# Folded weights and a turned refinement matrix, made behind the second linear layer and copied by ScalarE

### What does this kernel compute?

```python
def reference(x, adj, ...):
    # L0: largest eigenvalue of adj scales the graph filter; attention over 4 heads; MLP
    lam_max = eigvalsh(L)[-1] + 1e-8
    L_norm = 2.0 * L / lam_max - eye(N)
    ...
    m = gelu(x2 @ W1 + b1) @ W2 + b2
    # L1: agg = A_hat @ x, linear, batch norm, relu, linear (the second linear layer), batch norm
    agg = einsum('nm,bmd->bnd', A_hat, features)
    h = relu(_batchnorm(agg @ W1.T + b1, g1, be1)); out = _batchnorm(h @ W2.T + b2, g2, be2)
    # L2: attention with one head, then the refinement along the graph
    refined = attn @ V @ Wo + bo + x            # V = x @ Wv + bv, so V @ Wo = x @ (Wv Wo) + bv Wo
    delta = gamma * (einsum('nm,bmd->bnd', adj, refined) - refined)
    out = refined + delta * is_parent           # = G @ refined
    # L3: two graph layers and four LSTMs
    h = relu(adj @ (x @ Wg0 + bg0)); h = relu(adj @ (h @ Wg1 + bg1)); ...
```

### What does the change do?

The product for the MLP's bias stays behind the last squaring. The other folded weights and the turned G are made by TensorE behind the last chunk of `mm2`, in banks 3 and 0, and copied by ScalarE behind its last `aff` piece, ahead of `z`. G is written into the tile GT and turned in place through bank 0; BvSpread lies in bvo. VectorE no longer copies the turned G and the folded weights.

```diff
--- before.py
+++ after.py
@@ -319,6 +319,7 @@
         cs = sb("cs", [P, 1])
         Wvo = sb("Wvo", [P, D])
         bvo = sb("bvo", [P, D])
+        G, BvSpread = GT, bvo
         AggBias = sb("AggBias", [P, N])
         bl = sb("bl", [P, SKIP * GATES])
         eps = sb("eps", [P, 2 * J])
@@ -372,9 +373,7 @@
 
             Yt = [sb(f"Yt{i}", [P, 2, J, D], scope=sp_) for i in range(2)]
             Ah = sb("Ah", [P, J, N], scope=sp_)
-            G = sb("G", [P, J, N], scope=sp_)
             prod = sb("prod", [P, J, N], scope=sp_)
-            BvSpread = sb("BvSpread", [P, P], scope=sp_)
         PTs = [sb(f"PTs{i}", [P, J, HEADS, N], scope=sa) for i in range(2)]
 
         def tiles(name, dt=F32):
@@ -429,6 +428,7 @@
         Ob, Hb = bank[6], bank[7]
 
         C = bank[4:4 + OWN]
+        Fold, TurnedG = bank[3], bank[0]
         Tot, Turned = Wb
 
 
@@ -437,7 +437,7 @@
         s_adj, s_const, s_eye = sem("s_adj"), sem("s_const"), sem("s_eye")
         s_sq, s_sqe, s_part, s_tot = sem("s_sq"), sem("s_sqe"), sem("s_part"), sem("s_tot")
         s_upper = sem("s_upper")
-        s_deg, s_turned, s_read = sem("s_deg"), sem("s_turned"), sem("s_read")
+        s_deg, s_read = sem("s_deg"), sem("s_read")
 
         s_mats, POWER, NORM, AHAT, REFINE = sem("s_mats"), J, {}, 0, 0
         for n_, k in enumerate(NORMALISED):
@@ -445,9 +445,10 @@
         AHAT, REFINE = NORM[NORMALISED[0]] + 1, NORM[NORMALISED[0]] + 2
         SCALE = NORM[NORMALISED[-1]] + 1
 
-        TURN_AH, TURN_G = NORMALISED[0] + 2, NORMALISED[1] + 2
-        SQUARED = [[(J + 1) * k + m + 1 + (k >= TURN_AH) + (k >= TURN_G) for m in range(J + 1)]
-                   for k in range(SQUARINGS)]
+        TURN_AH = NORMALISED[0] + 2
+        SQUARED = [[(J + 1) * k + m + 1 + (k >= TURN_AH) for m in range(J + 1)] for k in range(SQUARINGS)]
+
+        FOLD_B1, FOLD_REST, FOLD_G = 1, 2, 3
         s_wc, s_xt = sem("s_wc"), [sem(f"s_xt{i}") for i in range(len(XT_GROUPS) - 1)]
         pre = sems("pre", ["wc", "y", "u", "yt", "U", "wm", "fold"])
         xin_in = [sem(f"xin_in{i}") for i in range(RING)]
@@ -865,6 +866,12 @@
 
             for a_, z_ in PIECES:
                 aff(a_, z_)
+            a.wait_ge(pre["fold"], FOLD_REST)
+            a.activation(Wvo[:], Fold[:, 0:P], ACT.Copy)
+            a.activation(bvo[:], Fold[:, P:2 * P], ACT.Copy)
+            a.activation(AggBias[:], Fold[:, N:2 * N], ACT.Copy, scale=col["L3_gnn_bg0"][:, 0:1])
+            a.wait_ge(pre["fold"], FOLD_G)
+            a.activation(GT[:], TurnedG[:].rearrange("p (j n) -> p j n", j=J), ACT.Copy)
             a.wait_ge(bnorm, SC_O)
 
             def z(b):
@@ -930,21 +937,25 @@
         def _(pt):
             pt.wait_ge(s_eye, 8)
 
-            def turn_matrix(bk, m):
+            def turn_matrix(bk, m, done):
                 for c in range(J):
                     for j in range(J):
                         mm = pt.transpose(bk[:, c * N + j * P:c * N + (j + 1) * P], m[:, j, c * P:(c + 1) * P], ident[:])
-                mm.then_inc(s_sq, 1)
+                mm.then_inc(done, 1)
+
+            def folded_bias():
+
+                for c in range(HC):
+                    mm = pt.matmul(Pb[1][:, N + c:N + c + 1], W1[:, c * P:(c + 1) * P], col["L0_gnn_b2"][:],
+                                   start=True, stop=True)
+                mm.then_inc(pre["fold"], 1)
 
             def folded_weights():
 
-                pt.matmul(Pb[1][:, 0:P], w["L2_gnn_WvT"][:], w["L2_gnn_Wo"][:], start=True, stop=True)
-                pt.matmul(Pb[1][:, P:2 * P], BvSpread[:], w["L2_gnn_Wo"][:], start=True, stop=True)
-                for c in range(HC):
-                    pt.matmul(Pb[1][:, N + c:N + c + 1], W1[:, c * P:(c + 1) * P], col["L0_gnn_b2"][:],
-                              start=True, stop=True)
+                pt.matmul(Fold[:, 0:P], w["L2_gnn_WvT"][:], w["L2_gnn_Wo"][:], start=True, stop=True)
+                pt.matmul(Fold[:, P:2 * P], BvSpread[:], w["L2_gnn_Wo"][:], start=True, stop=True)
                 for c in range(J):
-                    mm = pt.matmul(Pb[0][:, 0:N], ones[:], A_T[:, c, :], start=(c == 0), stop=(c == J - 1))
+                    mm = pt.matmul(Fold[:, N:2 * N], ones[:], A_T[:, c, :], start=(c == 0), stop=(c == J - 1))
                 mm.then_inc(pre["fold"], 1)
 
             def times_wc(k, between=None, late=False):
@@ -992,11 +1003,7 @@
                 src = Pw[k % 2]
                 if k == TURN_AH:
                     pt.wait_ge(s_mats, AHAT)
-                    turn_matrix(Turned, Ah)
-                if k == TURN_G:
-                    pt.wait_ge(s_mats, REFINE)
-                    pt.wait_ge(s_turned, 1)
-                    turn_matrix(Turned, G)
+                    turn_matrix(Turned, Ah, s_sq)
                 if k:
                     pt.wait_ge(s_sqe, k)
                 bk = (Sb, Pb)[k % 2]
@@ -1020,7 +1027,7 @@
                 multiply(*pre_turn(k), between=lower, late=k in NORMALISED)
 
             pt.wait_ge(s_sqe, SQUARINGS)
-            folded_weights()
+            folded_bias()
             total(REDUCTIONS - 1, Tot[:, 0:2], part[:, REDUCTIONS - 1, :])
 
             def product(bk, lhs, rhs, n_=P):
@@ -1222,7 +1229,9 @@
             x(1)
             for c in range(NCH):
                 mm2(c, c % 2)
-
+            folded_weights()
+            pt.wait_ge(B_["ev"], NCH - 1)
+            turn_matrix(TurnedG, G, pre["fold"])
 
             def later_x(b):
 
@@ -1426,19 +1435,14 @@
             def scaled_transpose():
                 d.wait_ge(s_sq, SQUARED[TURN_AH][0] - 1)
                 for j in range(J):
-                    e = d.tensor_scalar(AhT[:, j, :], Turned[:, j * N:(j + 1) * N],
-                                        deg[:, 4 * J + j:4 * J + j + 1], None, ALU.mult)
-                    chain(e) if j < J - 1 else e.then_inc(s_turned, 1)
-
-            def transposed_refinement():
-                d.wait_ge(s_sq, SQUARED[TURN_G][0] - 1)
-                chain(d.tensor_copy(GT[:], Turned[:].rearrange("p (j n) -> p j n", j=J)))
+                    chain(d.tensor_scalar(AhT[:, j, :], Turned[:, j * N:(j + 1) * N],
+                                          deg[:, 4 * J + j:4 * J + j + 1], None, ALU.mult))
 
 
             degrees()
             masks()
             chain.sync()
-            others = [(normalised_adjacency, refinement), (scaled_transpose,), (transposed_refinement,)]
+            others = [(normalised_adjacency, refinement), (scaled_transpose,), ()]
             for n_, k in enumerate(NORMALISED):
                 r = n_ + 1
                 d.wait_ge(s_sqe, k)
@@ -1468,11 +1472,8 @@
 
             def folded():
 
-                d.wait_ge(pre["fold"], 1)
-                chain(d.tensor_copy(Wvo[:], Pb[1][:, 0:P]))
-                chain(d.tensor_copy(bvo[:], Pb[1][:, P:2 * P]))
+                d.wait_ge(pre["fold"], FOLD_B1)
                 chain(d.tensor_tensor(b1g[:], col["L0_gnn_b1"][:], Pb[1][:, N:N + HC], ALU.subtract))
-                chain(d.tensor_scalar(AggBias[:], Pb[0][:, 0:N], col["L3_gnn_bg0"][:, 0:1], None, ALU.mult))
 
             def stats(k, u, done):
                 for j in range(J):
```

### What did one profiled run look like?

How to read it: one execution, slowest core, us unless ns; L and a number is a source line. 1 busy time by engine, 2 the same in 40 slices (tenths; PEclk the granted TensorE clock), 3 DMA queues, 4 the chain that set the end, 5 groups by cost and what they waited for, 6 DMA issues and landing times.

```text
span 577.2 us, 13313 instructions; the slowest of 8 cores (572.0 to 577.2 us)
## 1 busy us (share of the span) xinstructions
PE 535.6 (93%) x3987; PEld 433.5 (75%) x3987; DVE 403.4 (70%) x1688; ACT 418.6 (73%) x1184; POOL 259.5 (45%) x520
## 2 busy tenths in 40 slices
PE   4999999889999999999999999999997797999996
PEld 4899987668778768878878778777775544896895
DVE  5422566669879979979978988987868444474466
ACT  2544497788798798888888889789772792437674
POOL 1321463346765665665665554764576000420112
PEclk9999999999999999999999999999999798799999
DMA  8940000011011011011011010010000000001001
GB/s 256 332 143 1 1 3 2 1 37 39 2 39 38 2 38 39 2 37 39 2 39 38 1 39 1 2 38 2 2 1 1 1 1 0 2 27 47 1 1 38
DMA packets 14359, 19.23 MB, mean 33 GB/s; under 512 B 976, under 2 KB 10832, under 8 KB 13648
## 3 DMA queue, kind: packets, MB, share of 16 engines
q1 hardware_dynamic: 14288, 18.38, 10.4%
HBM read 17.33 MB, written 1.05 MB: 32 GB/s over the span
## 4 chain that ended last, share of the span: by engine, by line
PE 64%; ACT 11%; DVE 10%; issue 9%; POOL 5%; POOLq 0%; DVEq 0%; ACTq 0%
PE bank L1207 5%; PE bank L975 5%; PE bank L1086 5%; ACT Ex L787 5%; PE bank L1319 5%; PE bank L1077 4%; PE bank L1007 4%; PE bank L1041 4%; PE bank L1134 4%; PE bank L1028 3%; PE bank L1145 3%; PE bank L1180 3%; PE bank L1104 2%; PE bank L960 2%; PE bank L1033 2%
## 5 line engine op out<-in xcount | busy, mean ns | idle before, releaser
L787 ACT ACTIVATE Ex<-bank,nmax 128x256 f32<-128x256 f32 x256 | 119.2, 487 | 25.3 <-DVE nmax L1530 25.3
L1530 DVE CUSTOM_DVE_ANT_0 bank<-bank,MaskBias 128x256 f32<-128x256 f32 x256 | 100.6, 455 | 24.8 <-PE bank L1077 24.4
L618 POOL TENSOR_TENSOR rs<-ve,nhalf 128x2 f32<-128x2 f32 x104 | 73.5, 707 | 8.2
L1086 PE MATMUL bank<-ident,Ex 128*128 128x128 f32 x512 | 70.2, 274 | 2.7 <-ACT Ex L787 2.7
L800 ACT ACTIVATE PTs<-bank 128x512 f32<-128x512 f32 x128 | 70.8, 649 | 0.9 <-PE bank L1086 0.8
L1086 PEld LDWEIGHTS bank<-ident,Ex 128*128 128x128 f32 x512 | 58.9, 141 | 10.3 <-ACT Ex L787 6.0
L617 POOL TENSOR_TENSOR ve<-mv,eps 128x2 f32<-128x2 f32 x104 | 20.8, 200 | 92.2 <-DVE mv L1482 92.2
L787 ACT ACTIVATION_READ_ACCUMULATOR Ex<-bank,nmax 128x1 f32 x256 | 56.2, 219 | 0.0
L1479 DVE BATCH_NORM_STATS2 bn<-bank 128x6 f32<-128x128 f32 x144 | 35.4, 287 | 18.6 <-PE bank L1116 6.3
L605 POOL TENSOR_TENSOR Hall<-first,Yt 128x512 f32<-128x512 f32 x16 | 20.6, 1286 | 48.0 <-ACT Yt L734 48.0
L628 POOL TENSOR_TENSOR rs<-ve,nhalf 128x2 f32<-128x2 f32 x32 | 22.9, 715 | 36.7 <-DVE ve L1504 36.7
(11 more groups left out here) (253 smaller groups left out, 1349.1 us busy)
## 6 DMA issues: line engine op xcount, KB each, us to landing
Tring<-in_xT SPq DMA_DIRECT2D x16, 256.0 KB, 3.0
Xring<-in_x SPq DMA_DIRECT2D x16, 256.0 KB, 3.5
Hall<-in_xT SPq DMA_DIRECT2D x1, 2048.0 KB, 19.1
weights<-in_weights SPq DMA_DIRECT2D x1, 1152.0 KB, 11.5
Hall<-in_xT SPq DMA_DIRECT2D x1, 1024.0 KB, 13.4
Wih<-in_L_gnn_WihT SPq DMA_DIRECT2D x1, 1024.0 KB, 20.8
Whh<-in_L_gnn_WhhT SPq DMA_DIRECT2D x1, 1024.0 KB, 23.2
Hall<-in_xT SPq DMA_DIRECT2D x1, 768.0 KB, 8.5
```

Of the source, the lines that this page charges most:

```text
L618: return g.tensor_tensor(out_, tmp, nhalf[:, 0:n_], ALU.pow)
L787: e = a.activation(Ex[h][:, j, :], Hd[h][:, j * N:(j + 1) * N], ACT.Exp, scale=-1.0, bias=nmax[:, h, j:j + 1], accum_out=rsum[par][:, j, h ...
L1086: mm = pt.transpose(Hd[h][:, k * N + j * P:k * N + (j + 1) * P], Ex[h][:, j, k * P:(k + 1) * P], ident[:])
L1530: e = d.tensor_tensor_reduce(o, o, MaskBias[:, j, :], -1.0, LARGEST, ALU.add, ALU.min, nmax[:, h, j:j + 1])
```

### What were the times without the change?

| what | value |
|---|---|
| time, median of 3 runs | 580.96 us (580.46 to 587.1) |
| profiled execution: its own time, and its span | 579.28 us, 577.2 us (cores 572.0 to 577.2) |
| busy: PE / DVE / ACT / POOL | 535.6 / 403.4 / 418.6 / 259.5 us |
| ACT copy of 128x512 (page, PTs, L800) | 649 ns |
| ACT copy of 128x256 at 494.56 us (timeline, L890) | 0.38 us |
| DVE copies at 61.31 to 62.25 us (timeline, L1472, L1473, L1475) | 0.28, 0.28, 0.47 us |
| granted clock, 450.0 to 454.8 us | 0.87 |
| granted clock, 460.0 to 485.4 us | 0.99 |
| granted clock, 488.6 to 491.0, 491.0 to 494.0 and 494.0 to 496.9 us | 0.50, 0.50, 0.50 |
| granted clock, 496.9 to 500.0, and 500.0 to 510.0 us | 0.83, 1.00 |

### Did it help?

The edit cost 0.69% of the run time.

Over 20 executions of each, the changed kernel takes 585.87 us (585.23 to 586.7) and the kernel before 584.11 us (579.23 to 590.22). The ratio is 1.0069, 95% interval 1.0042 to 1.0096: slower, by about 4 us, and within 2%. The values of before lie in two groups, ten from 579.23 to 581.65 us and ten from 586.57 to 590.22 us; the ratio leaves executions out in which one die was clearly behind the other. The changed kernel has one group only, 5.5 us above the lower one of before (585.87 against a median of 580.42 us).

A forecast was written before the change was run, and what follows sets the result against it. Up to about 95 us the chain was taken as almost pure TensorE; behind the second linear layer the clock was the larger term. Likeliest 581.0 - 1.1 + 0.4 - 2.5 = 577.8 us; predicted 578.0, range 576.0 to 581.2.

The forecast's parts named there:

- The front gives 1.1 us: Up to about 95 us: turning (0.44 us) and about 0.7 us of folding leave TensorE's chain, 1.1 us less.
- ScalarE's four copies put the rescaling off by 0.4 us: Behind the second linear layer: copies wait for the folding, end near 488.35 us and delay ScalarE's first rescaling about 0.4 us.
- The clock stays up, with a chance of 0.55, for 2.5 us: Behind the second linear layer: TensorE's pause shrinks from 3.22 to 1.8 us, avoiding half speed; saves 2.5 us, chance 0.55.
- clock up: Likeliest case: full clock kept behind the second linear layer, 577.8 us in all; chance 0.55 that the clock stays up.
- clock down: Case in which the clock falls all the same behind the second linear layer: 580.3 us in all.
- The adverse case named in the forecast: Loop swallows the front's 1.1 us, clock falls behind the second linear layer, rescaling comes 0.5 us late: 581.5 us.

### Why was the prediction wrong: the clock stayed up, and on most cores a third level took the gain back?

In the 20 executions that gave the result, the changed kernel took 585.87 us against 584.11, ratio 1.0069 (1.0042 to 1.0096); 578.0 us with a range of 576.0 to 581.2 had been forecast. **The main cause is a granted TensorE clock of 0.81 from about 497.5 us nearly to the end, on both cores of at least one pair of neighbours in every execution** (44 of 80 pairs). Such cores span 582.2 to 584.7 us, the others of the same executions 570.9 to 574.3. The kernel ends with its slowest core, so one pair out of four is enough.

- *The front gives 1.1 us.* Right: the products moved off left the reduction waiting only for VectorE's sum; it started 1.15 us earlier, and the second linear layer ended at 484.21 instead of 485.38 us. The attention loop passed the gain on whole.
- *ScalarE's four copies put the rescaling off by 0.4 us.* Too much: from the layer's end to the first product behind the rescaling it took 3.23 us instead of 3.19. The four copies took 1.3 us (485.56 to 486.85) instead of the 1.5 of the forecast, and they ended near 486.85 us, where scale and shift were ready only at 486.75 anyway.
- *The clock stays up, with a chance of 0.55, for 2.5 us.* Right for the stretch behind the layer: with products in the pause, which left 1.48 of 3.22 us of it (1.8 had been forecast), the clock was 1.00 there on all eight cores, where before it had fallen to half on seven. The size was low: on a core without the 0.81, on another chip, the stretch from the layer's end to the kernel's took 573.9 - 485.5 = 88.4 us (the layer ended at 485.53 us in its trace), before 577.2 - 485.4 = 91.8, so 3.4 us net of the copies.
- *The step that failed*: both branches, clock up and clock down, let the rest of the kernel run at full clock as before, so a later fall stood in the sum at nothing. The estimate knew two levels, half and full. The run showed a third: with the clock up, six of eight cores went to 0.81 some 10 us behind the rescaling, which cost core 0 +7.5 us from the layer's end to the kernel's, instead of -2.5 + 0.4. The adverse case named in the forecast, 581.5 us, was made of a lost front, a fallen clock and a late rescaling; none of the three happened.

Why it is the clock and not the moved work: the old kernel with idle filler products in the same pause, and nothing else changed, took 587.16 us and showed the same 0.81. The changed kernel on a chip where pairs are seldom hit (1 of 16) took 576.31 us against 581.06 before, ratio 0.992 (0.990 to 0.994). So without the third level the change is worth 4.75 us, where the forecast's clock-up case had 3.2 (581.0 to 577.8 us). The same kernel, on the same chip, took 585.99 us in the one execution in which a pair was hit.

Why the old kernel may be hit less: at half clock behind its pause, five of its eight cores came back to full only at 497.25 to 498 us. In six profiles (the old kernel, the changed one, and four variants of the two), none of the 9 pairs with a core back as late as 496.0 us went to 0.81, and 13 of the 15 others did. Restoring a pause alone did not help: the changed kernel with a longer wait took 589.39 us, and with the moved products put in the middle of the linear layer 589.41 us, and in both the clock fell but was back early on some or all pairs. Filler ahead of the layer, with the pause behind it left alone, gave 587.13 us, with the clock back by 492 us on the two pairs of its profile that were hit. So what sets the spared pairs of these profiles apart is the late return of the clock, not the pause as such. This is a match over traces of several kernels, twice within one execution; the return was not itself set to a time in a run, so it isn't isolated and not shown as the cause.

The old kernel isn't free of the level either. In 19 of its executions on the chip where the variants ran, 13 of 76 pairs were over 581 us on both cores, some far over. The mean clocks of the unprofiled ones point both ways. In three executions (585.83, 586.67 and 586.72 us) the cores of the one pair hit had 0.968 or 0.969; with the 0.81 taking some 0.027 off the mean (0.995 against 0.968 between cores of the changed kernel's profile, an estimate), that leaves 0.995 to 0.996, so neither core had been at half clock for long. But in another (607.9 us) a pair spanned 583.5 and 588.3 us at 0.968 and 0.958, and 0.958 is, by the same estimate, what a late core (0.985) shows when it is hit. And in the result ten of the old kernel's 20 executions took 586.57 to 590.22 us, seven of them 588.17 or more; no clocks of their cores are on record, but they are longer than the executions with such an early pair. An early return doesn't suffice either: on the other chip, in three profiles of the changed kernel, the clock never fell behind the layer on any of 9 pairs, and one had the 0.81. So a late return makes a hit rarer at best; "never" holds for the six profiles only.

What stays open: why the rate differs so (44 of 80 pairs in the result, 1 of 16 on the other chip, with the same kernel), why two of 15 pairs were spared, what draws the level, and whether it needs more than two busy cores on a die: the changed kernel on cores 0, 2, 4 and 6 and on cores 0, 1, 4 and 5 took 575.58 and 575.75 us without it in eight executions, but on a chip where it was not run on all eight. The Trainium skill, "TensorE: Matmul & The Clock Gate", Part 1, has a peak-current limiter take the whole die to 13/16 of the clock, within about 5 to 20 us of a third core on it starting dense matmuls. The 13/16 agrees with the 0.81 here; the extent does not: in 228 pairs of neighbours, over the executions of the changed kernel and of its and the old kernel's variants (without the eight whose cores' neighbours are not recorded), the level took both cores 120 times and one alone never (told by spans over 581 us), and with four cores of one die running it took cores 2 and 3 (584.4 and 584.2 us) and left cores 0 and 1 at 572.8 and 573.9. Here the measurement decides.

### What carries over to other kernels?

A pause that costs the clock may also keep a lower clock away later: when a change removes half-speed time just ahead of a stretch full of TensorE work on all cores, price the case in which the clock then drops for the rest of the kernel (here 4.75 us of gain against some 11 us of loss on the cores that are hit). Look at every core's clock and not at the slowest's alone: two cores of the same execution, at 571.1 and 573.0 us and full clock, showed at once that the loss was not in the moved work, which all eight cores did. And repeat the measurement on another chip: the same pair of kernels was 0.7% slower in one set of runs and 0.8% faster in another.

### What did the runs show of the hardware that was not expected?

- The granted clock has a third level, 0.81, beside 1.00 and 0.50. It came 9 to 13.5 us after the rescaling's first product in every profiled case, between 497.25 and 501 us, and held until the last 1.5 us of core 0's span in the changed kernel.
- It falls on cores in pairs (0 and 1, 2 and 3, 4 and 5, 6 and 7): in 120 of 228 pairs of the changed kernel and the variants both spans were over 581 us, in none one alone.
- Its rate differs between sets of runs: with the changed kernel 44 of 80 pairs in the result; with it on eight, four and six cores of another chip 1 of 16, 1 of 8 and 1 of 12. Chip and time of running are not told apart.
- Four cores of one die are enough for it, and it can spare two of them: 584.4 and 584.2 us beside 572.8 and 573.9.
